# Three joints of a two-layer mixture-of-experts kernel with attention between: weights prepared inside a layer, expert results in another row order and sent piece by piece, another order in the first batch of attention

### What does this kernel compute?

```python
def _L0_ffn_ref(x, Wr, Wg, Wu, Wd):          # E = 8 experts, K = 2, DFF = 512
    scores = jax.nn.softmax(jnp.einsum('td,ed->te', xt, Wr), axis=-1)
    k_scores, k_ids = jax.lax.top_k(scores, K)
    k_w = k_scores / (k_scores.sum(axis=-1, keepdims=True) + eps)
    combine = jnp.sum(jax.nn.one_hot(k_ids, E, dtype=x.dtype) * k_w[..., None], axis=1)
    g = jnp.einsum('td,efd->etf', xt, Wg)
    u = jnp.einsum('td,efd->etf', xt, Wu)
    out_e = jnp.einsum('etf,edf->etd', jax.nn.relu(g) * u, Wd)
    out = jnp.einsum('te,etd->td', combine, out_e)
...
def _L0_attn_ref(x, ...):
    xn = _rms(x, w_norm_in)
    route_in = xn.mean(axis=1)
    logits = jax.nn.silu(route_in @ router_w1) @ router_w2 + router_b2
    probs = jax.nn.softmax(logits, axis=-1)
    ...
    _, ys = jax.lax.scan(ema_step, jnp.zeros((b, H, hd), x.dtype), xh)
    ...
    v = xn @ slr_wv
    a1 = jax.nn.softmax(jnp.einsum('bqd,bkd->bqk', q1, k1) * sc, axis=-1)
    a2 = jax.nn.softmax(jnp.einsum('bqd,bkd->bqk', q2, k2) * sc, axis=-1)
    slr_out = jnp.einsum('bqk,bkd->bqd', a1 - slr_lam * a2, v) @ slr_wo
    mixed = ssm_out + (p_medium + p_full)[:, None, None] * slr_out
    ...
    out = residual + _rms(jnp.concatenate([mixed, xn], axis=-1) @ mix_w, w_norm_out)
    ...
x = x + 0.5 * _L0_ffn_ref(_layernorm(x, axis=-1), ...)
x = x + _L0_attn_ref(_layernorm(x, axis=-1), ...)
x = x + 0.5 * _L0_ffn_ref(_layernorm(x, axis=-1), ...)
```

### What was edited?

The weights' block becomes a class whose parts are called inside the first layer: loads after the down weights of block NB-10, the rest beside block NB-8, with a buffer and a PSUM bank of the layer in the place of its own. Row numbers of ytok change from t*128+p to p*64+t, so that what a partition reads is contiguous (4 KB for each choice and batch in the place of eight rows of 512 bytes). A result block is sent in four pieces, each as soon as ScalarE has made it, and the last transpose but one of a layer comes one down product earlier. In attention's first batches VectorE adds the rows; the router's products come ahead of V and the row sums, and in the first batch the copies of V come behind the router's work. Attention gets a `cleanup_on_exit` of its own.

```diff
@@ -558,8 +558,8 @@
                                             xnd[:, ring(t), r, :], None).then_inc(scattered[g], 16)
 
         def pool_y(pool, i):
-            pool.wait_ge(y_done, NC * (i + 1))
             for c in range(NC):
+                pool.wait_ge(y_done, NC * i + c + 1)
                 pool.indirect_dma_start(ytok, bass.IndirectOffsetOnAxis(ap=rowid[:, i, c:c + 1], axis=0),
                                         ysb[:, i % YR, c, :], None).then_inc(sent[i % YR], 16)
 
@@ -577,7 +577,7 @@
             if k >= 3:
                 sp.wait_ge(x_done, k - 2)
             for r in (0, 1):
-                rows = ytok[r * T:r * T + T, :].rearrange("(t p) d -> p t d", p=P)[:, 8 * k:8 * k + 8, :]
+                rows = ytok[r * T:r * T + T, :].rearrange("(p t) d -> p t d", p=P)[:, 8 * k:8 * k + 8, :]
                 sp.dma_start(both(k)[:, r, :, :], rows).then_inc(yy_in[k % 3], 16)
 
         def pool_both(pool, k):
...
@@ -673,8 +673,13 @@
                 if i + 1 < NB:
                     sp_gu(sp, i + 1)
                 sp_d(sp, i)
+                if aw and i == NB - 10:
+                    sp.wait_ge(logits_ready, TILES // 4)
+                    aw.sp_load(sp, xT[:, 0, :])
                 if i + 2 < NB:
                     sp_xs(sp, i + 2)
+            if aw:
+                aw.sp_end(sp)
             for k in range(YR):
                 sp.wait_ge(sent[k], 16 * NC * len(range(k, NB, YR)))
             if not first:
@@ -711,11 +716,13 @@
                     if i >= 2 and f == 2:
                         pe_yB(pe, i - 2)
                     pe_side(pe, FS * i + f)
+                    if aw and (i, f) == (NB - 8, 0):
+                        aw.pe_fold(pe, psR[:, 0, :])
             pe_down(pe, NB - 2, FS - 1)
-            for f in range(FS):
+            pe_down(pe, NB - 1, 0)
+            pe_yB(pe, NB - 2)
+            for f in range(1, FS):
                 pe_down(pe, NB - 1, f)
-                if f == 1:
-                    pe_yB(pe, NB - 2)
             pe_yB(pe, NB - 1)
 
         @block.scalar
...
@@ -751,6 +758,8 @@
                         for c in range(2, NC):
                             act_y(act, i - 3, c)
                     act_side(act, n)
+                    if aw and (i, f) == (NB - 8, 2):
+                        aw.act_high(act, xT[:, 0, :])
                     act_hh(act, n)
             for c in range(2, NC):
                 act_y(act, NB - 3, c)
...
@@ -810,6 +819,10 @@
                         dve_meta(dve, i + 1)
                     dve_h(dve, n)
                     dve_side(dve, n)
+                    if aw and (i, f) == (NB - 8, 1):
+                        aw.dve_scale(dve, xT[:, 0, :])
+                    if aw and (i, f) == (NB - 8, 3):
+                        aw.dve_low(dve, xT[:, 0, :], psR[:, 0, :])
             dve_hl(dve, FS * NB - 1)
             if not first:
                 for k in range(pieces):
...
@@ -821,7 +834,7 @@
             nc.gpsimd.iota(jti[:, :], pattern=[[1, NB]], base=0, channel_multiplier=0)
             nc.gpsimd.iota(capi[:, :], pattern=[[CAP, E]], base=0, channel_multiplier=0)
             nc.gpsimd.iota(sparei[:, :], pattern=[[1, NC]], base=2 * T, channel_multiplier=NC)
-            nc.gpsimd.iota(idsi[:, :, :], pattern=[[T, 2], [P, TILES]], base=0, channel_multiplier=1).then_inc(made, 1)
+            nc.gpsimd.iota(idsi[:, :, :], pattern=[[T, 2], [1, TILES]], base=0, channel_multiplier=TILES).then_inc(made, 1)
             nc.gpsimd.memset(tri[:, :], 1.0)
             if first:
                 nc.gpsimd.memset(ident[:, :], 0.0)
...
@@ -847,52 +860,50 @@
                     pool_both(pool, k)
 
 
-def attention_constants(nc, persist, ins):
-
-    A = persist["attn"]
-    D = ins["mixA"].shape[0]
-    DH = A["DH"]
-    SC = float(DH) ** -0.5
-    with ExitStack() as ctx:
-        raw = ctx.enter_context(nc.sbuf_tensor("aw_raw", [P, 4, P], F32))
+class Constants:
+
+
+
+    def __init__(self, nc, ctx, persist, ins):
+        A = persist["attn"]
+        D = ins["mixA"].shape[0]
+        DH = A["DH"]
+        SC = float(DH) ** -0.5
         woT = ctx.enter_context(nc.sbuf_tensor("aw_woT", [P, DH], F32))
-        ps = ctx.enter_context(nc.psum_tensor("aw_ps", [P, 512], F32))
-        loaded = ctx.enter_context(nc.semaphore("aw_loaded"))
-        raw_in = ctx.enter_context(nc.semaphore("aw_raw_in"))
-        scaled = ctx.enter_context(nc.semaphore("aw_scaled"))
-        cleared = ctx.enter_context(nc.semaphore("aw_cleared"))
-        high = ctx.enter_context(nc.semaphore("aw_high"))
-        folded = ctx.enter_context(nc.semaphore("aw_folded"))
-        folding_in = ctx.enter_context(nc.semaphore("aw_folding_in"))
-        lam_in = ctx.enter_context(nc.semaphore("aw_lam_in"))
-        lam_done = ctx.enter_context(nc.semaphore("aw_lam_done"))
-        block = ctx.enter_context(nc.Block("aw"))
-
-        @block.sync
-        def _(sp):
+        loaded, raw_in, scaled, cleared, high, folded, folding_in, lam_in, lam_done = (
+            nc.alloc_semaphore("aw_" + n) for n in ("loaded", "raw_in", "scaled", "cleared", "high", "folded",
+                                                    "folding_in", "lam_in", "lam_done"))
+
+        def raw_at(space):
+
+            return space.rearrange("p (w c) -> p w c", c=P)
+
+        def sp_load(sp, space):
+            raw = raw_at(space)
             sp.dma_start(raw[:, :, :], ins["wproj"].rearrange("p (w c) -> p w c", c=P)).then_inc(raw_in, 16)
             sp.dma_start(woT[:, :], ins["woT"]).then_inc(folding_in, 16)
             sp.dma_start(A["mixA"][:, :], ins["mixA"]).then_inc(folding_in, 16)
             sp.dma_start(A["lam"][:, :], ins["lambdas"]).then_inc(lam_in, 16)
             sp.dma_start(A["w_in"][:, :], ins["w_in"]).then_inc(lam_in, 16)
-            for n in ("w_out", "slam", "lm", "lmT", "expand"):
+            for n in ("w_out", "slam", "lm", "lmT", "expand", "mixB", "wv", "w1", "w2", "b2", "compress", "publish"):
                 sp.dma_start(A[n][:, :], ins[n]).then_inc(loaded, 16)
+
+        def sp_end(sp):
             sp.wait_ge(loaded, 16 * 12)
 
-        @block.scalar
-        def _(act):
-            for n in ("mixB", "wv", "w1", "w2", "b2", "compress", "publish"):
-                act.dma_start(A[n][:, :], ins[n]).then_inc(loaded, 16)
+        def pe_fold(pe, ps):
+            pe.wait_ge(folding_in, 16 * 2)
+            nc.tensor.matmul(ps[0:DH, 0:D], woT[:, :], A["mixA"][:, :], start=True, stop=True).then_inc(folded, 1)
+
+        def act_high(act, space):
+            raw = raw_at(space)
             act.wait_ge(scaled, 1)
             nc.scalar.activation(A["wpH"][:, :], raw[:, :, :].rearrange("p w c -> p (w c)"), ACT.Copy).then_inc(high, 1)
 
-        @block.gpsimd
-        def _(pool):
-            nc.gpsimd.memset(A["half"][:, :], -0.5)
-            nc.gpsimd.memset(A["ones"][:, :], 1.0)
-
-        @block.vector
-        def _(dve):
+        def dve_scale(dve, space):
+            raw = raw_at(space)
+            nc.vector.memset(A["half"][:, :], -0.5)
+            nc.vector.memset(A["ones"][:, :], 1.0)
             nc.vector.memset(A["sgnQ"][:, :], 0.0)
             nc.vector.memset(A["sgnK"][:, :], 0.0).then_inc(cleared, 1)
             dve.wait_ge(cleared, 1)
@@ -900,20 +911,21 @@
             nc.vector.memset(A["sgnK"][2 * DH:3 * DH, :], -1.0)
             dve.wait_ge(raw_in, 16)
             nc.vector.tensor_scalar(raw[:, 0::2, :], raw[:, 0::2, :], SC, None, ALU.mult).then_inc(scaled, 1)
+            dve.wait_ge(lam_in, 32)
+            nc.vector.tensor_scalar(A["oml"][:, :], A["lam"][:, :], -1.0, 1.0, ALU.mult, ALU.add).then_inc(lam_done, 1)
+
+        def dve_low(dve, space, ps):
+            raw = raw_at(space)
             dve.wait_ge(high, 1)
             nc.vector.tensor_tensor(A["wpL"][:, :], raw[:, :, :].rearrange("p w c -> p (w c)"),
                                     A["wpH"][:, :].bitcast(F32), ALU.subtract)
-            dve.wait_ge(lam_in, 32)
-            nc.vector.tensor_scalar(A["oml"][:, :], A["lam"][:, :], -1.0, 1.0, ALU.mult, ALU.add).then_inc(lam_done, 1)
             dve.wait_ge(lam_done, 1)
             nc.vector.tensor_tensor(A["woml"][:, :], A["oml"][:, :], A["w_in"][:, :], ALU.mult)
             dve.wait_ge(folded, 1)
             nc.vector.tensor_copy(A["Wc"][:, :], ps[0:DH, 0:D])
 
-        @block.tensor
-        def _(pe):
-            pe.wait_ge(folding_in, 16 * 2)
-            nc.tensor.matmul(ps[0:DH, 0:D], woT[:, :], A["mixA"][:, :], start=True, stop=True).then_inc(folded, 1)
+        self.sp_load, self.sp_end, self.pe_fold, self.act_high = sp_load, sp_end, pe_fold, act_high
+        self.dve_scale, self.dve_low = dve_scale, dve_low
 
 
 def attention_phase(nc, persist, T, BATCH):
...
@@ -1011,7 +1023,7 @@
             if b >= 2:
                 sp.wait_ge(xc_done, b - 1)
             for r in (0, 1):
-                rows = ytok[r * T:r * T + T, :].rearrange("(t p) d -> p t d", p=P)[:, b * TT:b * TT + TT, :]
```

(66 more changed lines are left out.)

### What does the profiler show before the change?

The page is one execution under the profiler, slowest core; times in us unless marked ns, Lnnn a source line. Parts: engine busy times, 40 slices in busy tenths (PEclk is TensorE's granted clock), DMA queues, the critical chain, the costliest instruction groups (busy, mean ns, idle before and its releaser), DMA issues. The chain is left out here.

```text
span 1752.0 us, 22321 instructions
## 1 busy us (share of the span) xinstructions
PE 1345.2 (77%) x6294; PEld 1028.2 (59%) x6294; DVE 1141.3 (65%) x2924; ACT 972.5 (56%) x1971; POOL 723.3 (41%) x700
## 2 busy tenths in 40 slices
PE   2169999899980678888888888874169999899950
PEld 2157777677760455665666666653157777677740
DVE  7858887566641567778767686756367887566632
ACT  3236666576751468668576675741036666576640
POOL 1764777544443121213122120012756777543444
PEclk9999999999995669889788888885589999999985
DMA  9766666766623000000000000000266666766629
GB/s 307 277 214 195 215 219 218 254 221 216 235 84 95 25 25 25 1 25 2 24 1 1 0 1 1 1 1 14 83 211 203 215 217 219 258 227 213 228 71 260
DMA packets 109418, 232.04 MB, mean 132 GB/s; under 512 B 15792, under 2 KB 65776, under 8 KB 98288
## 3 DMA queue, kind: packets, MB, share of 16 engines
q1 hardware_dynamic: 90176, 192.85, 34.4%
q0 software_dynamic: 18176, 37.52, 6.0%
q10 hardware_dynamic: 944, 0.25, 0.1%
HBM read 171.51 MB, written 59.06 MB: 132 GB/s over the span
## 5 line engine op out<-in xcount | busy, mean ns | idle before, releaser
L563 POOL DMA_INDIRECT ytok<-ffn_ysb,ffn_rowid x312 | 312.8, 1003 | 323.8 <-ACT ffn_ysb L310 244.5
L508 DVE TENSOR_TENSOR ffn_hl<-ffn_h,ffn_hh 128x512 fp32r<-128x512 f32 x312 | 215.9, 692 | 166.1 <-ACT ffn_hh L296 164.0
L296 ACT ACTIVATE ffn_hh<-ffn_h 128x512 fp32r<-128x512 f32 x312 | 197.2, 632 | 225.9 <-DVE ffn_h L503 223.5
L557 POOL DMA_INDIRECT xsort<-ffn_xnd,ffn_sidx x256 | 262.0, 1023 | 137.3 <-issue 77.1
L503 DVE TENSOR_TENSOR ffn_h<-ffn_rg,ffn_psU 128x512 f32<-128x512 f32 x312 | 212.8, 682 | 74.1 <-PE ffn_psU L174 58.0
L289 ACT ACTIVATE ffn_rg<-ffn_psG 128x512 f32<-128x512 f32 x312 | 184.4, 591 | 76.8 <-PE ffn_psG L174 75.9
L1261 DVE TENSOR_REDUCE at_nmax<-at_psE 128x1 f32<-128x1024 f32 x128 | 150.3, 1215 | 6.5 <-PE at_psE L1255 6.0
L1269 ACT ACTIVATE at_Ex<-at_psE,at_nmax 128x1024 f32<-128x1024 f32 x128 | 140.9, 1109 | 2.9 <-DVE at_nmax L1261 2.9
L172 PE MATMUL ffn_psG<-ffn_xsh,ffn_W 128*128 128x512 f32 x312 | 140.1, 449 | 0.0
L244 PE MATMUL ffn_psY<-ffn_hh,ffn_W 128*128 128x512 f32 x312 | 129.5, 415 | 13.6 <-ACT ffn_yTs L302 13.3
L173 PE MATMUL ffn_psG<-ffn_xsh,ffn_W 128*128 128x512 f32 x312 | 125.1, 401 | 0.0
(11 more groups left out here) (251 smaller groups left out, 2812.3 us busy)
## 6 DMA issues: line engine op xcount, KB each, us to landing
ffn_W<-wsplit SPq DMA_DIRECT2D x78, 1024.0 KB, 5.2
ffn_W<-wsplit SPq DMA_DIRECT2D x78, 512.0 KB, 3.8
ffn_xs<-xsort SPq DMA_DIRECT2D x78, 260.0 KB, 3.9
wsplit<-ffn_W SPq DMA_DIRECT2D x8, 1536.0 KB, 7.7
at_yy<-ytok SPq DMA_DIRECT2D x16, 512.0 KB, 5.5
ffn_ysb<-ytok SPq DMA_DIRECT2D x16, 512.0 KB, 6.6
ffn_ysb<-in_weights SPq DMA_DIRECT2D x8, 768.0 KB, 8.5
ytok<-ffn_ysb,ffn_rowid POOLq DMA_INDIRECT x312, 3.2
```

The costliest lines, as they stand in the source:

```text
L296: nc.scalar.activation(hh[:, i % 2, f, :], h[:, n % 2, :], ACT.Copy).then_inc(hh_done, 1)
L508: nc.vector.tensor_tensor(hl[:, i % 2, f, :], h[:, n % 2, :], hh[:, i % 2, f, :].bitcast(F32), ALU.subtract).then_inc(hl_done, 1)
L557: pool.indirect_dma_start(xsort, bass.IndirectOffsetOnAxis(ap=sidx[:, t, r:r + 1], axis=0), xnd[:, ring(t), r, :], None).then_inc(scattere ...
L563: pool.indirect_dma_start(ytok, bass.IndirectOffsetOnAxis(ap=rowid[:, i, c:c + 1], axis=0), ysb[:, i % YR, c, :], None).then_inc(sent[i % ...
```

### What were the times without the change?

| what | before |
|---|---|
| time, median of 3 runs | 1755.02 us (1754.34 to 1755.73) |
| profiled execution | 1754.07 us, span 1752.0 us |
| busy share: PE, DVE, ACT, POOL | 77%, 65%, 56%, 41% |
| addition of 128x1024 on POOL and on DVE | 2.34 us, 1.22 us |
| last scatter of layer 1 issued, first work of the weights' block | 528.57 us, 538.07 us |
| first load of attention's ytok rows issued | 545.54 us |
| last work of attention, first of layer 2 | 1190.08 us, 1190.34 us |
| last scatter of layer 2 issued | 1701.19 us |

### What was predicted before the run?

Three mostly idle stretches (both joints around attention and the last 50 us) carry the change; TensorE and GpSimd's scatters set the layers. Sum 5 + 7.4 + 2.3 + 3 + 5 + 0.7 - 6 - 1 = 16.4 us: 1738.5 us, range 1732 to 1747.

### What happened to the run time?

The edit saved 1.4% of the run time.

| what | before | after |
|---|---|---|
| time, median | 1755.38 us (1754.34 to 1755.88, 4 runs) | 1732.84 us (1729.85 to 1735.52, 4 runs) |
| ratio after/before | | 0.9861 (0.9837 to 0.9886) |
| profiled execution | 1754.07 us, span 1752.0 us | 1735.52 us, span 1733.8 us |

The change made the kernel faster by 22.5 us by the medians and by 24.4 us by the ratio (0.0139 x 1755.02), in an interval of 20 to 28.6 us. The profiled execution is the slowest of the four of the changed kernel, and its span is 18.2 us shorter.

The account below looks back on a forecast made before the run.

Parts of the forecast that it names:

- weights' block off the path: Between layer 1 and attention: the weights' own block, 538.07 to 545.54 us, leaves the path, gaining 7.4 us.
- pieces, at the two layer ends: At each layer's end: two of twelve pieces can go ahead of the wait for all four, gaining 2.5 us, twice.
- pieces, inside the layers: Inside the layers, set by TensorE and GpSimd's scatter queue with almost no idle time: sending pieces gives next to nothing.
- first batch's additions on VectorE: Attention's first batch: two additions move from GpSimd (2.34 us each) to VectorE (1.22 us each), gaining 2.3 us.
- router's products first: Attention's first batch: 4 us of router work on VectorE run beside 7.2 us of products, gaining 3 us.
- longer packets, last stretch: Last stretch, bound by DMA engines: 4 KB packets cut a 1.57 MB piece from 4.8 to 4.2 us, gaining 5 us.
- longer packets, attention's first load: Attention's first load after layer 1: longer packets gain 0.7 us.
- cleanup behind attention: Joint from attention to layer 2: attention now ends in a cleanup, which costs 6 us.
- weights' work inside layer 1: Inside the first layer: the weights' work costs 1 us of VectorE, ScalarE and the load queue.
- The way to a slower kernel: Scattered rows 32 KB apart in DRAM slow each of 624 sends by 0.04 us, about 1762 us; slower: chance 0.03.

Follow-up runs that it names:

- the pair that differs in nothing else: The changed kernel with GpSimd again waiting for all four pieces of a block, 1737.57 us, and the changed kernel itself on the same chip, 1731.79 us.

### Why was the forecast right and wrong?

The change made the kernel 22.5 us faster by the medians (1755.38 to 1732.84 us, ratio 0.9861, 0.9837 to 0.9886). The forecast was 1738.5 us, a gain of 16.4 us, in a range of 1732 to 1747 us. The direction held. The measured median lies within 1 us of the range's low end, and the ratio times the time before, 1730.6 us, below it: the gain was undersized by 6 to 8 us.

The main cause is that the block which loads and prepares the attention weights left the path between layer 1 and attention. That joint fell from 16.96 to 9.54 us, with this fold as the only change the kernel took 1750.50 us beside 1757.25 us, and with the block put back into the changed kernel 1740.74 us beside 1732.50 us. A first run of that last kernel, on another chip, took 1733.54 us; the joint of its trace was as long, at 16.95 us, and 6.9 us less in layer 1, attention and layer 2 made up for it, part of it TensorE's clock. Why all of its executions were that short isn't shown. The second cause is the sending of results piece by piece: with whole blocks sent again the kernel took 1737.57 us beside 1731.79 us.

Term by term:

| term | forecast | measured in the stages |
|---|---|---|
| weights' block off the path | 7.4 us | 7.4 us |
| pieces, at the two layer ends | 5.0 us | 2.9 us |
| pieces, inside the layers | next to nothing | 4.3 us (means of 4 and 7 traces; 4.4 us in the pair that differs in nothing else) |
| first batch's additions on VectorE | 2.3 us | 0.5 us |
| router's products first | 3 us | 3.8 us |
| longer packets, last stretch | 5 us | 3.4 us in the first trace, 3.3 to 3.8 us in all |
| longer packets, attention's first load | 0.7 us | 0.9 us |
| cleanup behind attention | -6 us | -0.8 us |
| weights' work inside layer 1 | -1 us | -0.3 us (one interval between blocks, 9.80 us in the place of 9.49 us) |

The measured column adds up to 22.1 us. The spans of the two first traces differ by 18.2 us only, since inside the layers this pair gained 0.7 us and not 4.3.

- **The cleanup was the step that failed most.** The forecast took the 9.5 us between the last scatter of layer 1 and the next instruction, less 3 us for the landing, as the price of a cleanup. With the cleanup behind attention the joint took 1.07 us and with it taken out 0.28 us. What fills the 9.5 us could be read from the kernel before: the scatters had landed 1.3 us behind the last one's end, GpSimd's drain at the end of the layer held the barrier until 8.2 us behind its last scatter, and the cleanup took 1.0 us of the rest. Attention ends with no scatter of GpSimd behind it, and there only the price of the cleanup itself was added.
- **"Pieces give next to nothing inside the layers" failed as well.** It rested on one stretch of layer 2 in which GpSimd waited for results only 0.8 us beyond the 0.30 us that lie between any two of its sends. Right was that this queue sets when the last group's rows are there. Missed was that the backlog in that stretch had been built up by earlier waits for whole blocks: with pieces the last scatter of rows ended 3.3 us sooner in layer 1 (56.96 us behind block 14 in the place of 60.25 us), and the block that waits for it came 1.6 us sooner in the mean of the traces, and 0.8 us in layer 2. The other part, about 1.8 us over the two layers, lies in the long blocks: fewer of them ran at a lowered TensorE clock (3 of 42 against 9 of 24, 1.5 us each). That they go together was seen in eleven traces; what makes the clock fall in one and not in the other isn't shown.
- **The additions on VectorE were sized from each engine alone.** They did fall from 4.7 to 2.5 us for batch 0. But batch 1's additions now run on VectorE while GpSimd computes batch 0's roots: its first two instructions took 1.12 and 2.61 us in the place of 0.25 and 1.68 us, and 1.8 of the 2.3 us were lost. The Trainium skill, in "SBUF — State Buffer", section "SBUF: two separate sides", says that VectorE and GpSimd share one pair of ports, and that of a VectorE operation with two SBUF inputs and a GpSimd operation that reads SBUF the one that starts first holds it to its end while the other blocks. The trace agrees: VectorE's addition of two SBUF inputs had started first, and GpSimd's 1.12 us instruction ended at 547.35 us, 0.1 us after VectorE's addition (547.25 us).
- **The layer ends were oversized** because two pieces going ahead were taken as 2 x 1.26 us. But ScalarE has the first piece of that block only 1.8 us sooner than the fourth, so the first send starts 20.25 us behind the last block's transpose with whole blocks and 18.48 us with pieces; and the second send then took 1.27 us in the place of 0.97 us at both ends in all seven traces with pieces, which isn't explained. 1.45 us are left at each end.
- **The router's products first was right in its mechanism.** The router's second product had waited 4.22 us for the router's chain and waits 0.58 us for the row sums now; the stage gave 3.8 us in the place of 3 us.
- **The last stretch was a step of the right mechanism.** The rate per unit of DMA share rose from 278 to 338 GB/s (331 at 0.98, with the row order alone), close to the forecast 343, and late in the stretch a piece took 4.0 us in the place of 4.85 us. But in its middle two pieces took 5.1 and 5.9 us at 273 GB/s, which kept the gain at 3.4 us. The stretch is no longer bound by the DMA engines throughout: their share fell to 0.68 and 0.70 in two windows of 2 us there (1696 to 1698 and 1702 to 1704 us), where the kernel before had kept it at 1.11 or more from 1706 to 1742 us. The loads of the fourth piece go out 6.9 us after those of the third, when the first piece is added up and its buffer free. Whether more buffers would help, no run tried.
- **The way to a slower kernel did not come about.** The forecast saw 0.04 us more for each of 624 sends, and 1762 us. The profile's list has 312 sends of results, not 624, so 0.04 us each would have made 12.5 us, and about 1751 us by the forecast's own sum. With the new row order alone the sends landed in 3.3 us by the median, 3.2 us before. With pieces they landed in 3.9 to 4.2 us, and nothing on the path waited for that.

The errors partly cancelled: the cleanup's 5.2 us too many and the 4.3 us left out inside the layers made the gain too small, the ends, the additions and the last stretch (5.5 us together) made it too large; three smaller terms (the router's products, the first load and the work inside layer 1) were 1.7 us too low together.

### What carries over to other kernels?

Before putting a price on a cleanup, list the drains, barriers and semaphore instructions of the joint it is read from: here a drain of GpSimd took most of the 9.5 us, and the cleanup 1 us. The drain still stands in the changed kernel, and is the next thing to look at. A queue engine that shows no idle time in a stretch may owe its backlog to waits before it, so look back to where it last ran dry before calling a finer wait worthless. Before moving work from GpSimd to VectorE, look at what GpSimd does in the same microseconds; and where single executions of a kernel spread by 6 us, compare stages and put the partners on one chip, since a term of 7 us first seemed to be worth 1.

### What did the runs show of the hardware?

- TensorE's granted clock moves the time without any change of the kernel. From the router's second product to the first scores the stage took 15.0 us at a clock of 0.88 and 19.0 us at 0.50 (1.2 GHz throughout) in two executions of one kernel; attention behind it took 585 to 591.5 us in the eleven traces. In both executions TensorE had done one product of 0.6 us in the 47 us before attention's first transposes, and small products from there to this stage.
- The clock also drops inside busy layers: a long block at 0.88 takes 14.5 us, at 1.00 13.0 us.
- Loads in packets of 512 bytes kept the DMA engines at a share of 1.17 for 325 GB/s, loads of 4 KB reached 392 GB/s at 1.07, and 331 at 0.98 over a longer window. The Trainium skill, in "DMA: Bandwidth & Descriptors", section "Specifications", gives 512 B as the least transfer for line rate; these windows show that here something was still to be gained above it.
- The 1 MB load at the joint was hardly quicker for it (6.22 to 5.32 us). By the 392 GB/s of the late window it would take 2.7 us, an estimate; what the rest of the 5.32 us is, the traces don't tell.
- GpSimd's drain at the end of the first layer was over 8.24 us behind its last scatter in all eleven traces, though the last landing came 1.3 us behind it; a drain behind two memsets, in the weights' block, took 0.28 us.
- A cleanup of semaphores with its barrier took 1.0 us behind layer 1 and 0.8 us behind attention.
